# Local attention of a fused transformer kernel: queries and keys turned in later slots, rotated ones held in three buffers

## The chip, the cores and the metric
The kernel runs on one core of one Trainium2 chip. The metric is the device time of one execution in microseconds (us); the median of three runs stands for the kernel. The engines are named as the profile names them: PE (TensorE matmul) and PEld (its weight loads), DVE (VectorE), ACT (ScalarE), POOL (GpSimd) and SP (SyncE).

## The reference, cut to what matters
Four layers of cross attention and feed-forward follow each other on a tensor of 8 batches, 256 positions and 128 channels. The change lies in the feed-forward block of layer 0, which has two depths, each with a local attention:

```python
h = shift_token(x)
q, k, v = split(h @ wqkv)                 # 8 heads of 64
q, k = l2norm(q) * qs, l2norm(k) * ksc
q, k = rotary_xpos(q, k)                  # q*cos*scale + rotate_half(q)*sin*scale, k alike
o = local_attention(q, k, v)              # keys of the own window of 64 and the one before
x = x + o @ wo
```

Everything else (layers 0 to 3, their cross attentions and expert blocks) is the same before and after.

## The kernel before, in words
`local_phase` runs once for each depth. A batch `b` has two tiles of 128 tokens (`t` = 0, 1) and 8 heads, handled as four pairs. There is a global row of slots, from -13 to 39, and pair `u` = 4`b` + `c` is scored in slot `u`. Each engine walks the slots in order and does in each slot a fixed list of jobs; the table of constants at the head of the function says in which slot, relative to a batch's first pair, each step of the two tiles falls. So the slots repeat every four: what happens to batch `b` in slot `j` happens to batch `b` + 1 in slot `j` + 4. A batch's cycle below is four such slots, called slot 0 to 3 by their number modulo 4.

The steps for the queries and keys of one tile are:
- MAKE: PE multiplies into the PSUM banks `bankq` and `bankk` (L1731); ACT copies them to `raw` (L1819), and in the first two batches squares them too.
- ROTATE: DVE makes three products, of cosines into `rotating[...]` (L1881) and of sines into `swapped` (L1885, L1886); POOL squares `raw` (L1668).
- JOIN: POOL adds `swapped` to the rotated ones (L1674).
- MEASURE: DVE sums the squares (L1897), and for the second tile ACT takes roots (L1837). INVERT: DVE (L1903, L1905).
- DIVIDE: POOL multiplies by the inverse norms (L1688).
- TURN: PE transposes the rotated and divided tile into the same banks `bankq` and `bankk`, eight transposes (L1742); ACT copies the keys to `kT` (L1829) and DVE the queries to `qT` (L1912).

VALUE (L1762, L1844) makes the values and OUT (L1771, L1919) projects the result. Within a slot PE does: scores (L1699), MAKE, TURN, transposes of the probabilities of pair `j` - 2 (L1754), VALUE, OUT, weighing of pair `j` - 3 (L1709). DVE does: reciprocal (L1852), a copy of turned probabilities (L1858), the masking and maximum of pair `j` (L1868), ROTATE, MEASURE, INVERT, the copy to `qT`, OUT. ACT does: the other copy of turned probabilities (L1793), the copy of the weighed output (L1800), four exponentials (L1805), the copies to `raw`, the copy to `kT`, the roots, the copy of the values. POOL does: squares, JOIN, two normalising products of pair `j` - 1 (L1678, L1680), DIVIDE.

`qT` and `kT` have two buffers, by `b % 2`. A copy into them for batch `b` therefore waits until the last pair of batch `b` - 2 has been scored, and that pair's slot is 4`b` - 5:

```python
if b >= 2:
    dve.wait_ge(a.scored, CH * (b - 1))
```

The rotated tiles have two buffers also, the tensors `m.h` and `m.o`. DVE's ROTATE of batch `b` waits for the TURN of batch `b` - 2 (L1876). The banks `bankq` and `bankk` are shared by MAKE and TURN: `free_qk` holds the waits that PE makes before it writes them again.

Of the kernel before, what the change touches and what calls it, by code (L numbers as in the profile page):

```python
# [15 lines left out]
P = 128  # L16
# [6 lines left out]
QT = S // P  # L23
# [6 lines left out]
WIDE = 64  # L30
# [70 lines left out]
def each(ap, n):  # L101

    return ap.unsqueeze(len(ap.shape)).broadcast_to([*ap.shape, n])
# [280 lines left out]
def wide(ap):  # L384

    return ap[:, :, :].rearrange("p t c -> p (t c)")
# [1250 lines left out]
def local_phase(nc, m, name, w, y, turn_cos, turn_sin, fetch=None):  # L1637

    CH, W = CHUNKS_L0F, CHUNKS_L0F * P
    h = WIDE // 2  # L1640
    MAKE, ROTATE, MEASURE, JOIN = (-13, -12), (-12, -11), (-10, -9), (-10, -9)
    INVERT, DIVIDE, TURN, VALUE, OUT = (-8,), (-7, -6), (-6, -3), (-3, -2), (8, 11)
    with Phase(nc, name) as ph:
        a = Bands(ph)
        fetch_sync(ph, fetch)
        nth = lambda b, t: QT * b + t + 1
        bankq, bankk, bankv = (m.pG[:, n, :] for n in range(3))
        rotating = [wide(r).rearrange("p (t a n) -> p t a n", t=QT, n=W) for r in (m.h, m.o)]
        swapped = m.key_mask[:, :].bitcast(F32).rearrange("p (t a n) -> p t a n", t=QT, n=W)
        first, second = slice(0, P), slice(P + WIDE, 3 * P)  # L1650
        prob = lambda u: m.prob[:, u % 3, :, :]
# [3 lines left out]
        def by_head(ap):  # L1655
            return ap.rearrange("p a (h d) -> p a h d", d=WIDE)

        @ph.block.gpsimd
        def _(pool):
            pool.memset(m.prob[:, :, :, P:P + WIDE].rearrange("p u i n -> p (u i) n"), 0.0).then_inc(a.blanked, 1)  # L1660
            for j in a.slots:
                at = a.tile_at(j, ROTATE)
                if at is not None and at[0] >= a.START:
                    b, t = at
                    pool.wait_ge(a.taken_raw, nth(b, t))
                    pool.wait_ge(a.summed, nth(b - 1, t))
                    raw = m.raw[:, t].rearrange("p a n -> p (a n)")
                    pool.tensor_tensor(m.squares[:, t, :], raw, raw, ALU.mult).then_inc(a.squared, 1)  # L1668
                at = a.tile_at(j, JOIN)
                if at is not None:  # L1670
                    b, t = at
                    pool.wait_ge(a.rotated, nth(b, t))
                    here = rotating[b % 2][:, t]
                    pool.tensor_tensor(here, here, swapped[:, t], ALU.add).then_inc(a.joined, 1)  # L1674
                u = j - 1
                if a.is_pair(u):
                    pool.wait_ge(a.reversed, u + 1)
                    pool.tensor_tensor(prob(u)[:, :, first], prob(u)[:, :, first],  # L1678
                                       each(m.inverse[:, u % 3, :, 0], P), ALU.mult)
                    pool.tensor_tensor(prob(u)[:, :, second], prob(u)[:, :, second],  # L1680
                                       each(m.inverse[:, u % 3, :, 1], P + WIDE), ALU.mult).then_inc(a.normed, 1)
                at = a.tile_at(j, DIVIDE)
                if at is not None:
                    b, t = at
                    pool.wait_ge(a.inverted, b + 1)
                    pool.wait_ge(a.joined, nth(b, t))
                    heads = rotating[b % 2][:, t].rearrange("p a (h d) -> p (a h) d", d=WIDE)
                    pool.tensor_tensor(heads, heads, each(m.inv_norm[:, t, :], WIDE), ALU.mult).then_inc(a.divided, 1)  # L1688

        @ph.block.tensor  # L1690
        def _(pe):
# [23 lines left out]
            for j in a.slots:  # L1715
                if a.is_pair(j):
                    b, c = a.where(j)
                    if c == 0:
                        pe.wait_ge(a.taken_q, nth(b, 1))
                        pe.wait_ge(a.taken_k, nth(b, 1))  # L1720
                    if j > 0:
                        pe.wait_ge(a.topped, 4 * j)
                    scores(j)
                at = a.tile_at(j, MAKE)
                if at is not None:
                    b, t = at
                    for taken in free_qk:
                        pe.wait_ge(*taken)
                    tokens = m.hT[:, b * S + t * P:b * S + (t + 1) * P]
                    for n, bank in enumerate((bankq, bankk)):  # L1730
                        last = pe.matmul(bank, tokens, w["wqkv"][:, n * W:(n + 1) * W], start=True, stop=True)  # L1731
                    last.then_inc(a.made_qk, 1)
                    free_qk = ((a.taken_raw, nth(b, t)),)
                at = a.tile_at(j, TURN)
                if at is not None:
                    b, t = at
                    for taken in free_qk:
                        pe.wait_ge(*taken)
                    pe.wait_ge(a.divided, nth(b, t))
                    for n, bank in enumerate((bankq, bankk)):  # L1740
                        for c in range(CH):
                            last = pe.transpose(bank[:, c * P:(c + 1) * P], rotating[b % 2][:, t, n, c * P:(c + 1) * P],  # L1742
                                                m.k["ident"])
                    last.then_inc(a.turned_qk, 1)
                    free_qk = ((a.taken_q, nth(b, t)), (a.taken_k, nth(b, t)))
                u = j - 2
                if a.is_pair(u):
                    pe.wait_ge(a.normed, u + 1)
                    if u > 0:
                        pe.wait_ge(a.first_copied, u)  # L1750
                        pe.wait_ge(a.second_copied, u)
                    for i in range(2):
                        for block in range(3):
                            last = pe.transpose(m.pT[:, i, block * P:(block + 1) * P],  # L1754
                                                prob(u)[:, i, block * P:(block + 1) * P], m.k["ident"])
                    last.then_inc(a.turned, 1)
                at = a.tile_at(j, VALUE)
                if at is not None:
                    b, t = at
                    if free_v is not None:  # L1760
                        pe.wait_ge(*free_v)
                    pe.matmul(bankv, m.hT[:, b * S + t * P:b * S + (t + 1) * P], w["wqkv"][:, 2 * W:3 * W], start=True,  # L1762
                              stop=True).then_inc(a.made_v, 1)
                    free_v = (a.taken_v, nth(b, t))
                at = a.tile_at(j, OUT)
                if at is not None:
                    b, t = at
                    pe.wait_ge(*free_v)
                    pe.wait_ge(a.weighed_out, CH * (b + 1))
                    for c in range(CH):  # L1770
                        last = pe.matmul(bankv[:, 0:C], m.oT[:, b % 2, c, t * P:(t + 1) * P],  # L1771
                                         w["wo"][:, c * C:(c + 1) * C], start=c == 0, stop=c == CH - 1)
                    last.then_inc(a.projected, 1)
                    free_v = (a.added, nth(b, t))
                u = j - 3
                if a.is_pair(u):
                    b, c = a.where(u)
                    pe.wait_ge(a.first_copied, u + 1)
                    pe.wait_ge(a.second_copied, u + 1)
                    pe.wait_ge(a.taken_v, nth(b, 1))  # L1780
                    if u > 0:
                        pe.wait_ge(a.weighed_out, u)
                    weigh(u)
# [63 lines left out]
        def _(dve):  # L1847
            for j in a.slots:
# [23 lines left out]
                if turn is not None:  # L1872
                    b, t = turn
                    dve.wait_ge(a.taken_raw, nth(b, t))
                    if b >= 2:
                        dve.wait_ge(a.turned_qk, nth(b - 2, t))  # L1876
                    qk, out, sw = by_head(m.raw[:, t]), by_head(rotating[b % 2][:, t]), by_head(swapped[:, t])
                    at = slice(t, 4, 2)
                    cos = turn_cos[:, at, :].unsqueeze(2).broadcast_to([P, 2, L0F_HEADS, WIDE])
                    sin = turn_sin[:, at, :].unsqueeze(2).broadcast_to([P, 2, L0F_HEADS, WIDE])  # L1880
                    dve.tensor_tensor(out, qk, cos, ALU.mult)  # L1881
# [7 lines left out]
                if at is not None:  # L1889
                    b, t = at  # L1890
# [9 lines left out]
                if at is not None:  # L1900
                    b = at[0]
# [5 lines left out]
                if at is not None:  # L1907
                    b, t = at
# [6 lines left out]
                if at is not None:  # L1915
                    b, t = at
                    dve.wait_ge(a.projected, nth(b, t))
                    here = y[:, b * QT + t, :]
# [1162 lines left out]
```

## Time and profile before

| | us |
|---|---|
| median of 3 runs | 2705.88 |
| lowest and highest of them | 2700.48, 2706.79 |
| the profiled execution, its own time | 2693.54 |
| its span from first to last instruction | 2691.8 |
| first scores of the second depth to its last stalled copy | 600.76 to 728.03 |

The span is one execution. Positions in it (like 683.15) are microseconds from its start. The granted clock of TensorE is a share of full speed (2.4 GHz); its mean over the span is 0.872.

### The profile page before, as it was taken

The page shows a single profiled execution, that of the slowest core. Times are in us where ns is not written, and L with a number is a line of the kernel's source. Part 1 is how long each engine was busy: PE and PEld are TensorE (multiplying, and loading weights), DVE is VectorE, ACT ScalarE, POOL GpSimd, SP SyncE. Part 2 cuts the span into 40 slices and gives each one's busy share as a digit, 9 for nine tenths or more (in the row PEclk, how much of TensorE's full clock was granted, in tenths as well). Part 3 has the DMA queues.
Part 4 walks back from the last instruction along what each step waited for, and adds up shares of the span by engine and source line. Part 5 has one row for each costly group of instructions (what it writes and reads, how often), then busy time and mean ns, then how long its engine had stood idle before and what let it go on. Part 6 is the DMA issues. An engine that isn't in the chain of part 4 may idle for free. (4 is left out here: it accounts for less than half of the span.)

```text
span 2691.8 us, 41906 instructions
## 1 busy us (share of the span) xinstructions
PE 2024.8 (75%) x14328; PEld 1256.2 (47%) x14329; DVE 1507.6 (56%) x3591; ACT 1222.6 (45%) x2855; POOL 1103.1 (41%) x1086
## 2 busy tenths in 40 slices
PE   3892588757874888769369958499999999649837
PEld 1442256525652232347247734256666666425425
DVE  5666776467655777434565443445555555567533
ACT  1562368336741566613124322266666666414412
POOL 2320786049711333044100034166767676435222
PEclk7896799869986799979779878699999999869958
DMA  5730000020002432012110012300000000033102
GB/s 144 84 37 6 1 1 1 1 95 1 1 1 51 81 47 40 13 44 57 42 53 1 1 57 64 102 19 1 1 1 1 1 1 1 1 36 47 18 25 60
DMA packets 80028, 83.71 MB, mean 31 GB/s; under 512 B 13984, under 2 KB 75168, under 8 KB 78784
## 3 DMA queue, kind: packets, MB, share of 16 engines
q1 hardware_dynamic: 67568, 59.82, 11.4%
q0 software_dynamic: 10528, 20.44, 2.3%
q8 instruction: 121, 1.98, 0.3%
q10 hardware_dynamic: 1728, 0.79, 0.2%
q14 instruction: 83, 0.68, 0.1%
HBM read 42.39 MB, written 19.05 MB: 23 GB/s over the span
## 5 line engine op out<-in xcount | busy, mean ns | idle before, releaser
L2282 POOL TENSOR_SCALAR L3x_prob<-L3x_prob,L3x_inverse 128x512 f32<-128x512 f32 x256 | 396.2, 1567 | 183.2 <-DVE L3x_inverse L2460 183.2
L2422 DVE CUSTOM_DVE_ANT_0 L3x_prob<-L3x_pS,L3x_mask_now 128x512 f32<-128x512 f32 x256 | 166.0, 686 | 147.8 <-PE L3x_pS L2290 147.8
L2367 ACT ACTIVATE L3x_prob<-L3x_prob,L3x_row_top 128x512 f32<-128x512 f32 x256 | 183.1, 716 | 73.0 <-DVE L3x_row_top L2422 73.0
L922 DVE TENSOR_REDUCE L1x_row_top<-L1x_pS 128x2 f32<-128x1024 f32 x128 | 155.1, 1223 | 61.5 <-PE L1x_pS L737 61.1
L866 ACT ACTIVATE L1x_prob_by_key<-L1x_pX 128x512 f32<-128x512 f32 x256 | 146.0, 597 | 89.4 <-PE L1x_pX L744 85.5
L2303 PE MATMUL L3x_pT<-const,L3x_prob 128*128 128x128 f32 x1024 | 136.8, 277 | 11.0 <-POOL L3x_prob L2282 11.0
L2290 PE MATMUL L3x_pS<-L3x_kT,L3x_qT 64*128 64x512 f32 x512 | 128.7, 621 | 0.0
L2303 PEld LDWEIGHTS L3x_pT<-const,L3x_prob 128*128 128x128 f32 x1024 | 115.2, 142 | 25.7 <-POOL L3x_prob L2282 15.0
L2359 PE MATMUL L3x_pO<-L3x_probT,L3x_v 128*64 128x256 f32 x1024 | 125.6, 388 | 0.7 <-ACT L3x_o_turned L2408 0.7
L1805 ACT ACTIVATE L0f_prob<-L0f_prob,L0f_row_top 128x128 f32<-128x128 f32 (+1 forms) x256 | 106.5, 422 | 38.4 <-DVE L0f_row_top L1868 37.8
L2429 DVE COPY L3x_probT<-L3x_pT 128x512 f32<-128x512 f32 x128 | 88.5, 692 | 39.3 <-PE L3x_pT L2303 39.1
L744 PE MATMUL L1x_pX<-L1x_query_stack,L1x_key_stack 53*128 53x256 bf16 x512 | 97.3, 283 | 16.8 <-DMA L1x_key_stack<-key_mask 13.2
L1731 PE MATMUL L0f_pG<-fw,hT 128*128 128x512 f32 x128 | 78.0, 740 | 42.2 <-DVE L0f_qT L1912 18.5
L737 PE MATMUL L1x_pS<-L1x_key_stack,L1x_query_stack 51*128 51x512 bf16 x256 | 98.3, 427 | 10.9 <-DMA L1x_key_stack<-key_mask 8.3
L922 DVE TENSOR_REDUCE L0x_row_top<-L0x_pS 128x2 f32<-128x1024 f32 x64 | 78.0, 1223 | 43.8 <-PE L0x_pS L737 43.1
L2782 ACT ACTIVATE L3f_prob_by_key<-L3f_pX 128x512 f32<-128x512 f32 x96 | 53.8, 595 | 104.8 <-PE L3f_pX L2656 102.4
L541 PE MATMUL W_pS<-const,xn 128*128 128x128 f32 x112 | 25.2, 418 | 98.5 <-DVE xn L429 98.5
L866 ACT ACTIVATE L0x_prob_by_key<-L0x_pX 128x512 f32<-128x512 f32 x128 | 73.2, 596 | 56.3 <-PE L0x_pX L744 55.8
L2359 PEld LDWEIGHTS L3x_pO<-L3x_probT,L3x_v 128*64 128x64 f32 x1024 | 68.5, 137 | 39.8 <-issue 12.2
L752 PE MATMUL L1x_pO<-L1x_prob_by_key,L1x_value_ones 128*9 128x256 f32 x1024 | 83.0, 400 | 1.1 <-ACT xn L860 1.1
L2290 PEld LDWEIGHTS L3x_pS<-L3x_kT,L3x_qT 64*128 64x128 f32 x512 | 44.6, 188 | 79.2 <-issue 79.2
L1868 DVE CUSTOM_DVE_ANT_0 L0f_prob<-L0f_pS,fw 128x128 f32<-128x128 f32 (+1 forms) x256 | 67.2, 318 | 23.2 <-PE L0f_pS L1699 23.2
(504 smaller groups left out, 5301.7 us busy)
## 6 DMA issues: line engine op xcount, KB each, us to landing
L0x_key_stack<-xw SPq DMA_DIRECT2D x48, 128.0 KB
L1x_key_stack<-xw SPq DMA_DIRECT2D x96, 64.0 KB
L3f_stacks<-L3f_qk_part SPq DMA_DIRECT2D x96, 64.0 KB
fw<-in_f_L3f SPq DMA_DIRECT2D x1, 4483.5 KB
fw<-in_f_L1f POOLq DMA_DIRECT2D x1, 4359.0 KB
fw<-in_f_L0f POOLq DMA_DIRECT2D x1, 3890.0 KB
fw<-in_f_L2f SPq DMA_DIRECT2D x1, 3460.0 KB, 11.7
L0x_query_stack<-xw SPq DMA_DIRECT2D x42, 64.0 KB
```

The lines of the kernel that those rows point to most:

```text
L737: return pe.matmul(m.pS[:, j % 2, t * SK:(t + 1) * SK], m.qS[at:at + rows, b % 3, a.chunk(h), t * P:(t + 1) * P], m.kS[at:at + rows, b % 3 ...
L744: return pe.matmul(m.pX[:, c // 2, c % 2 * S:(c % 2 + 1) * S], m.kS[at:at + rows, b % 3, a.chunk(h), c * P:(c + 1) * P], m.qS[at:at + rows ...
L866: act.activation(m.prob[:, n % 8, 2 * half:2 * half + 2, :], m.pX[:, half, :].rearrange("p (c n) -> p c n", n=S), ACT.Exp).then_inc(a.expe ...
L922: dve.tensor_reduce(m.top[:, g % 3, at:at + 2], m.pS[:, j % 2, :].rearrange("p (t k) -> p t k", k=SK), AX_X, ALU.max, negate=True).then_in ...
L1805: act.activation(prob(j)[:, i, part], prob(j)[:, i, part], ACT.Exp, scale=-1.0, bias=m.top[:, j % 3, i, t:t + 1], accum_out=m.total[:, j % ...
L2282: pool.tensor_scalar(prob(u, h, t), prob(u, h, t), m.inverse[:, u % 2, h, t:t + 1], None, ALU.mult).then_inc(a.normed, 1)
L2290: last = pe.matmul(m.pS[:, 2 * t + h, :], m.qT[at:at + WIDE, u % 3, t * P:(t + 1) * P], m.kT[at:at + WIDE, u % 3, :], start=True, stop=True)
L2303: last = pe.transpose(m.pT[:, half, (c * QT + t) * P:(c * QT + t + 1) * P], prob(u, h, t)[:, at:at + P], m.k["ident"])
L2359: last = pe.matmul(m.pO[at:at + WIDE, 0:S], m.v[:, p % 5, t, at:at + WIDE], probT(p, h)[:, t, :], start=t == 0, stop=t == KT - 1)
L2367: act.activation(prob(u, h, t), prob(u, h, t), ACT.Exp, scale=-1.0, bias=m.top[:, u % 2, h, t:t + 1], accum_out=m.total[:, u % 2, h, t:t + ...
L2422: dve.tensor_tensor_reduce(prob(u, h, t), m.pS[:, 2 * t + h, :], m.mask_now[:, b % 2, :], -1.0, 3.0e38, ALU.add, ALU.min, accum_out=m.top[ ...
L2429: dve.tensor_copy(probT(u, h)[:, 2:4, :], turned_half(1)).then_inc(a.high_copied, 1)
```

## The change
Two things are done. The constant TURN goes from (-6, -3) to (-3, -2): the first tile of a batch is turned three slots later than before, the second one slot later; both are now turned four slots behind their own division. The jobs of a slot stay of the same kind: TURN falls into the slots 1 and 2 before and after, but in slot 1 it is now the first tile's and in slot 2 the second's, of one and the same batch. And the rotated tiles get a third buffer, the tensor `m.sel`, which nothing else uses in this phase; ROTATE of batch `b` waits for the TURN of batch `b` - 3.

```diff
-    INVERT, DIVIDE, TURN, VALUE, OUT = (-8,), (-7, -6), (-6, -3), (-3, -2), (8, 11)
+    INVERT, DIVIDE, TURN, VALUE, OUT = (-8,), (-7, -6), (-3, -2), (-3, -2), (8, 11)
...
-        rotating = [wide(r).rearrange("p (t a n) -> p t a n", t=QT, n=W) for r in (m.h, m.o)]
+        rotating = [wide(r).rearrange("p (t a n) -> p t a n", t=QT, n=W) for r in (m.h, m.o, m.sel)]
...
-                    here = rotating[b % 2][:, t]
+                    here = rotating[b % 3][:, t]
...
-                    heads = rotating[b % 2][:, t].rearrange("p a (h d) -> p (a h) d", d=WIDE)
+                    heads = rotating[b % 3][:, t].rearrange("p a (h d) -> p (a h) d", d=WIDE)
...
-                            last = pe.transpose(bank[:, c * P:(c + 1) * P], rotating[b % 2][:, t, n, c * P:(c + 1) * P],
+                            last = pe.transpose(bank[:, c * P:(c + 1) * P], rotating[b % 3][:, t, n, c * P:(c + 1) * P],
...
-                    if b >= 2:
-                        dve.wait_ge(a.turned_qk, nth(b - 2, t))
-                    qk, out, sw = by_head(m.raw[:, t]), by_head(rotating[b % 2][:, t]), by_head(swapped[:, t])
+                    if b >= 3:
+                        dve.wait_ge(a.turned_qk, nth(b - 3, t))
+                    qk, out, sw = by_head(m.raw[:, t]), by_head(rotating[b % 3][:, t]), by_head(swapped[:, t])
```

## Rows read from the trace of the kernel before

**Rows 1.** The page's first line.

```profile
span 2691.8 us, 41906 instructions
```

**Rows 2.** Waits, 255 to 475 us: engine, line, releaser: us, times, longest.

```profile
DVE L0f_qT L1912 <- PE L0f_pS L1699: 23.6, 6, 4.6
ACT L0f_kT L1829 <- PE L0f_pS L1699: 23.0, 6, 4.7
```

**Rows 3.** Timeline, DVE, second depth: start, us, line, [idle before and releaser].

```profile
618.25 0.69 DVE L1912 COPY L0f_qT<-L0f_pG 128x512 f32<-128x512 f32 x1 [4.07 <-PE L0f_pS L1699]
...
665.38 0.69 DVE L1912 COPY L0f_qT<-L0f_pG 128x512 f32<-128x512 f32 x1 [4.55 <-PE L0f_pS L1699]
...
687.40 0.69 DVE L1912 COPY L0f_qT<-L0f_pG 128x512 f32<-128x512 f32 x1 [2.92 <-PE L0f_pS L1699]
...
711.06 0.69 DVE L1912 COPY L0f_qT<-L0f_pG 128x512 f32<-128x512 f32 x1 [4.56 <-PE L0f_pS L1699]
```

**Rows 4.** Timeline, PE, second depth: TURN of slot 2 and the scores.

```profile
659.50 1.06 PE L1742 MATMUL L0f_pG<-const,h 128*128 128x128 f32 x8 [2.99 <-POOL h L1688]
664.45 0.82 PE L1699 MATMUL L0f_pS<-L0f_kT,L0f_qT 64*128 64x128 f32 x8
...
683.15 1.06 PE L1742 MATMUL L0f_pG<-const,o 128*128 128x128 f32 x8 [2.82 <-POOL o L1688]
686.46 0.82 PE L1699 MATMUL L0f_pS<-L0f_kT,L0f_qT 64*128 64x128 f32 x8
692.41 0.82 PE L1699 MATMUL L0f_pS<-L0f_kT,L0f_qT 64*128 64x128 f32 x8
697.43 0.82 PE L1699 MATMUL L0f_pS<-L0f_kT,L0f_qT 64*128 64x128 f32 x8
```

**Rows 5.** Busy us (count) by engine, granted clock: the phase, one cycle of POOL.

```profile
688.50:710.52 22.02, 19.20 (x146) 14.04 (x146) 16.22 (x52) 15.17 (x49) 20.39 (x16) 0.92 0.01 2
...
547.50:762.00 214.50, 161.51 (x1140) 106.95 (x1142) 145.37 (x429) 130.20 (x410) 150.61 (x108) 0.88 0.09 31
```

**Rows 6.** Waits of POOL, 688.5 to 710.5 us.

```profile
POOL L0f_squares L1668 <- ACT L0f_raw L1819: 1.6, 1, 1.6
```

**Rows 7.** PE alone in two slots' second parts: us, busy, granted clock.

```profile
659.40:664.40 5.00, 4.90 (x28) 0.66 0.00 0
683.10:686.40 3.30, 3.25 (x28) 1.00 0.00 0
```

**Rows 8.** Timeline, all engines: a ROTATE beside POOL's work.

```profile
699.59 1.42 DVE L1881 TENSOR_TENSOR o<-L0f_raw,xw 128x1024 f32<-128x1024 f32 x1
...
699.89 1.60 POOL L1678 TENSOR_TENSOR L0f_prob<-L0f_prob,L0f_inverse 128x256 f32<-128x256 f32 x1
...
701.45 1.27 POOL L1680 TENSOR_TENSOR L0f_prob<-L0f_prob,L0f_inverse 128x384 f32<-128x384 f32 x1
...
701.96 1.31 DVE L1886 TENSOR_TENSOR key_mask<-L0f_raw,xw 128x512 f32<-128x512 f32 x1
```

**Rows 9.** Durations by tile, ns, min/median/max, first and last start.

```profile
L1678 POOL TENSOR_TENSOR L0f_prob<-L0f_prob,L0f_inverse x64: 602/614/1597, 321.6 to 757.8; 128x256 f32<-128x256 f32 x64
L1680 POOL TENSOR_TENSOR L0f_prob<-L0f_prob,L0f_inverse x64: 817/829/1811, 323.2 to 758.4; 128x384 f32<-128x384 f32 x64
```

**Rows 10.** Durations by tile, DVE's products, the same columns.

```profile
L1886 DVE TENSOR_TENSOR key_mask<-L0f_raw,xw x32: 678/1306/2823, 268.9 to 702.0; 128x512 f32<-128x512 f32 x32
...
L1881 DVE TENSOR_TENSOR h<-L0f_raw,xw x16: 1161/1444/1880, 267.2 to 677.4; 128x1024 f32<-128x1024 f32 x16
```

**Rows 11.** Timeline, 572 to 603 us: the way to the second depth's first scores.

```profile
576.50 3.78 PE L1731 MATMUL L0f_pG<-fw,hT 128*128 128x512 f32 x4 [5.16 <-DVE L0f_qT L1912]
...
587.62 1.80 DVE L1881 TENSOR_TENSOR h<-L0f_raw,xw 128x1024 f32<-128x1024 f32 x1 [1.58 <-PE L0f_pG L1742]
...
595.12 1.97 PE L1742 MATMUL L0f_pG<-const,o 128*128 128x128 f32 x8 [6.75 <-DVE L0f_qT L1912]
...
600.76 0.82 PE L1699 MATMUL L0f_pS<-L0f_kT,L0f_qT 64*128 64x128 f32 x8
```

## The prediction on record
> **What bounds the kernel now.** The span is 2691.8 us [rows 1]; the edit touches only the two local attentions, about 214 us each, so I read those stretches and left the rest. I first took the busy time by engine: in the second depth's phase PE was busy 161.51 us, POOL 150.61, DVE 145.37 and ACT 130.20 of 214.50 [rows 5]. The reader should see that four engines are each busy for well over half and none is full: the order of the slots, not one engine, sets the pace.
>
> Then the waits. DVE's copy to `qT` waited six times for the scores of L1699, 23.6 us, and ACT's copy to `kT` six times, 23.0 us, in the first depth alone [rows 2]; the timeline shows the same stall in the second depth, 4.07, 4.55, 2.92 and 4.56 us [rows 3]. The code says why. The first tile of batch `b` is turned in slot 4`b` - 6, but its buffer in `qT` is free only after the scores of slot 4`b` - 5. So in slot 2 both DVE and ACT stand still until PE has finished the rest of that slot and started the next. What PE is late with in that slot is the third thing to read: its TURN waited 2.99 or 2.82 us for POOL's division, which is one slot behind it [rows 4].
>
> The timeline then gives the rhythm. From stall to stall, 618.25 to 711.06, there are four cycles in 92.81 us; 665.38 to 687.40 is 22.02 [rows 3], and the other three are near 23.6. The short one is the one whose slot 2 ran with the clock granted in full: from TURN to the next scores it took 683.15 to 686.46, 3.31 us, at 1.00; the other 659.50 to 664.45, 4.95 us, at 0.66 [rows 4, 7]. The slow passage costs 1.64 us.
>
> **The change, part by part.** No instruction is added: the same 256 transposes, 32 + 32 copies and 96 products, and four fewer waits, since `b >= 3` replaces `b >= 2` for two tiles in two depths; I count zero. `m.sel` has the shape of `m.h`, so the products into it are the same instructions, and the buffer costs nothing.
>
> *The scored wait.* With the first tile turned in slot 4`b` - 3 and the second in 4`b` - 2, the scores of slot 4`b` - 5 are two and three slots old. The stall of both engines goes, and so does PE's wait for POOL's division, now four slots old. What is late next? I walk the ring that is left. In slot 2 PE's TURN of the second tile writes the banks of slot 1's TURN, so it waits for DVE's `qT` copy, which is at the end of DVE's slot 1, behind a ROTATE. From there: TURN to the scores of slot 3, 3.31 us at full clock [rows 4]; slot 3 and slot 0, each as 692.41 to 697.43, 5.02 us, so 10.04 [rows 4]; scores of slot 1 to the start of its ROTATE, 697.43 to 699.59, 2.16; the ROTATE, 699.59 to 703.27 (701.96 + 1.31), 3.68 [rows 4, 8]; the copy, 0.69 [rows 3]. Sum 3.31 + 10.04 + 2.16 + 3.68 + 0.69 = 19.9 us for a cycle; with the slow passage of slot 2, 21.5.
>
> *POOL as the next bound.* POOL was busy 20.39 us of a cycle of 22.02 and had one hole of 1.6 us [rows 5, 6]. So 20.4 is a floor as its work runs now. But DVE and POOL stretch each other. DVE's products take 1.16 us (L1881) and 0.68 (L1886, and L1885 the same) when alone, and 1.42 and 1.31 beside POOL; POOL's L1678 takes 0.61 alone and 1.60 beside the ROTATE, L1680 0.83 and 1.27, at most 1.81 [rows 8 to 10]. Starts and ends alternate there: they seem to take turns. In the hole of 1.6 us a part of a ROTATE ran for free; once POOL is always fed, that part blocks it too, by about one such stretch, 1.81 - 0.83 = 0.98. Then a cycle is 20.39 + 0.98 = 21.4 us. The Trainium skill, "SBUF — State Buffer", section "SBUF: two separate sides", says that VectorE with two SBUF inputs and a GpSimd operation that reads SBUF contend for a shared port pair under an exclusive lock, the loser blocked for the whole instruction. By that rule the cycle would be 22.6 us (rival C), by the rows alone 21.4; the trace agrees with it in kind, with 0.61 against 1.60 us.
>
> There is one more unknown in the ring. Whether DVE's first product is issued before or after POOL's squares end decides whether its last product stands behind a division: L1886 then took up to 2.82 us in place of 1.31 [rows 8, 10], 1.5 more. So the ring lies between 19.9 and 19.9 + 1.64 + 1.5 = 23.0, and POOL's floor between 20.4 and 21.4. PE's gap before slot 2's TURN (end of the scores to the end of the `qT` copy) stays about as long as it was, so I expect the slow passage to come back in some of the cycles. I take 21.7 us: above POOL's 21.4, and a little for a passage or an order that goes badly. Four cycles are then 86.8 in place of 92.81: 6.0 us. The first cycle of a depth, with its stall of 4.07 us [rows 3], I count like the 23.6 ones: 1.9 us.
>
> *The start of each phase.* PE's MAKE of batch 2 stood 5.16 us behind the `qT` copy of batch 0's first tile, because the banks held a TURN [rows 11]. That TURN is now later, so this wait goes. The second such wait, 6.75 us before 595.12, is for a `qT` copy behind a ROTATE [rows 11]; it moves to the TURN of batch 0's second tile and stays. DVE's ROTATE also no longer waits 1.58 us for a TURN [rows 11]. DVE itself has some 4 us of work between those points that is not saved, so I bound the earlier first scores between 3.3 and 6.7 us (5.16 + 1.58) and take 5.2.
>
> *The end.* Batch 7's second tile is turned one slot later, among slots with nothing but pairs, +1.06 us for its eight transposes [rows 4]; the last stall, behind which nothing is made any more, gives about as much back, for the 0.69 us copy [rows 3] and what follows it leave DVE's way. I count zero for the two, with 1 us to each side.
>
> Sum for a depth: 5.2 + 1.9 + 6.0 = 13.1 us; for two, 26.2. Against the profiled execution that is 2693.54 - 26.2 = 2667.3; that execution was 12.3 us under the median, so for the median 2705.88 - 26.2 = 2679.7, say **2680 us**.
>
> **Rivals.**
> - A, the forecast: stalls gone, cycle 21.0 to 22.3. Chance 0.45. Its own range, by 4 x 1.3 + 1.3 = 6.5 us between its ends for a depth: 2673 to 2686.
> - B, the ring wins: POOL's stretches shrink, as its work falls elsewhere against the ROTATE, and the clock holds. Cycle 19.9 to 20.6; at 19.9 four cycles give 92.81 - 79.6 = 13.2, the first 3.7, the start 6: 22.9 a depth, 2660. For it: PE has short gaps only. Against: POOL's 20.39 busy. Chance 0.18.
> - C, full exclusion: POOL's cycle without stretches is 20.39 - 2 x (0.98 + 0.44) = 17.55 us, DVE's two ROTATEs alone 2 x (1.16 + 0.68 + 0.68) = 5.04 [rows 5, 8 to 10]; never at once makes 22.6. Four cycles give 2.4, the first 1.0, the start 3.3 (its lower bound): 6.7 a depth, 2692.5. Against: a cycle of 22.02 with a hole was measured. For: the slow clock of slot 2 leads to nearly the same figure. Chance 0.22. The Trainium skill's page on SBUF, the section named above, is the rule behind this rival.
> - D, the stall only changes its name: PE's TURN in slot 2 waits for the copy behind a stretched ROTATE, slow clock each time, cycles of 23.0 to 23.4. Left is little more than the start: 2695 to 2705, no change that can be told. Chance 0.09.
> - E, slower: both ROTATEs of a cycle run with each product behind a POOL operation, as at the start, where one and the copy took 587.62 to 595.12, 7.5 us, so 6.8 without the copy [rows 3, 11]. The ring is then 19.9 + 3.1 = 23.0, and the ROTATE of slot 0 pushes the maxima of slot 1 by up to the same 3.1: 26.1. Four cycles lose 11.6, the first 2.5, the start gives 5.2: 8.9 a depth, 2724. It decides from a cycle of 24.3 on, where five cycles lose what the start gives (5 x 24.3 = 92.81 + 23.6 + 5.2). For it: POOL loses its hole, and a late POOL meets ROTATE with its longest operations. Against: in that case POOL gets time to catch up. Chance 0.06.
>
> **How the numbers follow.** About 0.3%, 8 us, is what a measurement of this kernel can tell from no change. A, B and C are all faster by more: 0.85. D is the same, 0.09, and E slower, 0.06. The range takes in B's 2660 and C's 2692.5, with a little for the spread of the median: 2658 to 2695; it leaves out E and most of D.
>
> **What would show it.** L1912 and L1829 no longer wait for L1699. PE's TURN waits for L1912 or for `raw`, not for L1688. The stalled cycles shrink to 21 to 22.3 us; POOL's hole before L1668 shrinks or goes, and its waits for L1852 too. Scores of the first pair come some 5 us earlier after the phase's start. If POOL's busy time in a cycle falls under 20, B was nearer; if L1885 and L1886 have medians near 2 us, E. The prediction is wrong if a new wait of 2 us and more a cycle stands at PE's TURN together with a clock near 0.66 in every slot 2.

## The result, and the profile after

The changed kernel took 2683.3 us in the median of six runs (2679.8 to 2688.8); the kernel before, in six runs of both series, 2706.3 (2698.1 to 2706.9). The ratio is 0.9934, with a 95% interval of 0.9919 to 0.9949: 18 us faster (14 to 22). The two medians alone differ by 23 us; the ratio with its interval is what is used below. A second series, beside other kernels, gave 0.9903 (0.9878 to 0.9929), 26 us. The forecast was 26 us, from 2705.9 to 2680, with a range of 2658 to 2695.

The head of the page of the changed kernel, span and busy time (answers to [rows 1]):

```profile
span 2682.6 us, 41900 instructions
## 1 busy us (share of the span) xinstructions
PE 2037.4 (76%) x14328; PEld 1263.5 (47%) x14329; DVE 1524.2 (57%) x3591; ACT 1224.0 (46%) x2855; POOL 1105.1 (41%) x1086
```

Next its waits in the second depth, first DVE's longest three, then PE's and POOL's (engine, line, releaser: us, times, longest):

```profile
DVE L0f_prob L1868 <- PE L0f_pS L1699: 22.6, 21, 3.0
DVE xn L1919 <- PE L0f_pG L1771: 17.0, 13, 3.7
DVE h L1881 <- ACT L0f_squares L1821: 9.9, 2, 6.4
```

```profile
PE L0f_pG L1742 <- DVE L0f_qT L1912: 22.0, 6, 9.5
```

```profile
POOL L0f_prob L1678 <- DVE L0f_inverse L1852: 23.6, 14, 2.7
POOL L0f_squares L1668 <- ACT L0f_raw L1819: 11.5, 4, 3.9
```

The stalls of [rows 2, 3] are gone: no wait of L1912 or L1829 for L1699 is left, where there had been twelve of DVE. In their place PE's TURN waits for the query copy, 22.0 us in this depth, of which 9.5 stand ahead of the first scores. Of POOL's holes those ahead of the squares have halved (22.4 us before, 11.5 now), those ahead of the normalising products have stayed (23.1 and 23.6). DVE waits longer for the scores than before (11.8 us, now 22.6).

The starts of the scores cut each depth into stretches. The table is worked out from PE's timeline of each profile: the start counts from the phase's first MAKE (261.42 and 547.54 before, 261.35 and 537.00 after), the last column is the sum of both depths against before.

| kernel, depth | start to scores 0 | scores 0 to 3 | four cycles, 3 to 19 | 19 to 23 | 23 to 31 | faster, both depths |
|---|---|---|---|---|---|---|
| before, 1st | 52.96 | 16.38 | 92.82 | 16.97 | 27.39 | |
| before, 2nd | 53.22 | 16.55 | 92.81 | 16.98 | 27.39 | |
| changed, 1st | 49.04 | 15.35 | 93.29 | 15.64 | 26.55 | |
| changed, 2nd | 49.61 | 15.09 | 89.75 | 19.15 | 26.55 | 13.5 |

Three things stand in it. The phases give back 13.5 us, half of the 26.2 forecast for them. Most of that, 7.5 of 13.5, comes before the first scores. And the four cycles, each of which had held a stall, are no shorter in the first depth and 3.1 us shorter in the second; but there the stretch behind them is longer by 2.2. From scores 3 to 23 both depths of the changed kernel take the same 108.9 us, where before both took 109.8. So all these cycles together gave 0.9 us a depth. The single cycles of the second depth are 20.86, 22.70, 26.73 and 19.46 us, where before they were 22.0 or about 23.6. Here are PE's granted clock and every engine's busy time in the last three (us, PE, PEld, DVE, ACT, POOL, clock):

```profile
622.56:645.26 22.70, 19.26 (x143) 13.28 (x141) 19.88 (x54) 16.69 (x53) 22.70 (x18) 0.92 0.00 1
645.26:671.99 26.73, 20.49 (x150) 14.43 (x148) 22.30 (x54) 16.38 (x52) 24.62 (x16) 0.87 0.00 1
671.99:691.45 19.46, 18.31 (x151) 12.87 (x149) 16.32 (x54) 16.18 (x52) 14.17 (x11) 1.00 0.01 3
```

In the long cycle DVE is busy 22.30 us with 54 instructions, in the short one 16.32 with as many. POOL is busy 24.62 and 14.17 us, but with 16 and 11 instructions, as one cycle's work runs over into the next. The timeline shows the place. These are rows of the long cycle, all engines:

```profile
655.48 2.24 POOL L1668 TENSOR_TENSOR L0f_squares<-L0f_raw 128x1024 f32<-128x1024 f32 x1
...
655.90 1.86 DVE L1903 TENSOR_SCALAR L0f_norm<-L0f_inv_norm 128x32 f32<-128x32 f32 x1
...
658.46 0.61 POOL L1678 TENSOR_TENSOR L0f_prob<-L0f_prob,L0f_inverse 128x256 f32<-128x256 f32 x1 [0.73 <-DVE L0f_inverse L1852]
...
659.71 1.22 DVE L1881 TENSOR_TENSOR h<-L0f_raw,xw 128x1024 f32<-128x1024 f32 x1
659.81 2.88 POOL L1688 TENSOR_TENSOR sel<-sel,L0f_inv_norm 128x1024 f32<-128x1024 f32 x1
...
660.86 2.38 DVE L1885 TENSOR_TENSOR key_mask<-L0f_raw,xw 128x512 f32<-128x512 f32 x1
...
662.65 2.78 POOL L1674 TENSOR_TENSOR h<-h,key_mask 128x1024 f32<-128x1024 f32 x1
663.16 2.82 DVE L1886 TENSOR_TENSOR key_mask<-L0f_raw,xw 128x512 f32<-128x512 f32 x1
665.91 0.68 DVE L1912 COPY L0f_qT<-L0f_pG 128x512 f32<-128x512 f32 x1
...
666.64 1.97 PE L1742 MATMUL L0f_pG<-const,o 128*128 128x128 f32 x8 [4.41 <-DVE L0f_qT L1912]
```

DVE's ROTATE meets POOL's DIVIDE and JOIN, 2.88 and 2.78 us here, in place of the short normalising products of [rows 8]. It is DVE that is late, not POOL: POOL stood idle 0.73 us for DVE's reciprocal (L1852), had its normalising products done at 659.85, as the ROTATE began, and so had the DIVIDE next. L1885 takes 2.38 us and L1886 2.82, for 0.68 alone; even the tiny bound of the norms, L1903, takes 1.86 beside the squares. The ROTATE lasts 6.3 us from start to end (659.71 to 665.98) in place of 3.7. PE stands 4.41 us at the second TURN, and after it the clock is low. The clock in the passage from second TURN to scores, in the three cycles:

```profile
640.40:645.20 4.80, 4.74 (x28) 0.68 0.00 0
666.60:671.90 5.30, 5.26 (x28) 0.60 0.00 0
688.10:691.40 3.30, 3.30 (x28) 1.00 0.02 5
```

The slow passage of [rows 4, 7], 4.95 us at 0.66, has stayed in two of the three cycles (4.80 and 5.30 us); it is 3.30 where the clock was granted in full. Finally the start of the second depth, PE's first late TURN and the first scores (against [rows 11]):

```profile
580.68 1.97 PE L1742 MATMUL L0f_pG<-const,h 128*128 128x128 f32 x8 [9.50 <-DVE L0f_qT L1912]
586.61 0.82 PE L1699 MATMUL L0f_pS<-L0f_kT,L0f_qT 64*128 64x128 f32 x8
```

The wait of 5.16 us at MAKE is gone, and the one of 6.75 us at the TURN has grown to 9.50.

### The profile page after: what moved, and what is told of

It is laid out like the page before. It is cut to its first block and busy times, and to the rows that moved or that the text cites. A ratio compares the mean times of both kernels' runs of the same rounds, so it can differ in the third digit from the quotient of the medians.

```text
span 2682.6 us, 41900 instructions
## 1 busy us (share of the span) xinstructions
PE 2037.4 (76%) x14328; PEld 1263.5 (47%) x14329; DVE 1524.2 (57%) x3591; ACT 1224.0 (46%) x2855; POOL 1105.1 (41%) x1086
## 5 line engine op out<-in xcount | busy, mean ns | idle before, releaser
L1731 PE MATMUL L0f_pG<-fw,hT 128*128 128x512 f32 x128 | 82.2, 775 | 26.8 <-ACT L0f_squares L1821 17.4
```

## The experiments

Ratios are against the kernel before, on the same chip; the gains in the phases are from the starts of the scores, as in the table above, both depths together. Each expectation names its own theory A; most often it is that the cycles are held by the ring from the query copy through the second TURN and by POOL and DVE stretching each other. The changed kernel was run beside the first four experiments only. Where a later one is compared with it, the comparison goes over two ratios, each against the kernel before.

**The changed kernel again.** No edit.

> The changed kernel once more, to see which of its features recur. In its first profile both phases gave 13.5 us back against the profile of before (first scores of the first pair 3.9 and 3.6 us earlier after the phase's start, five cycles of scores only 0.9 us shorter in sum, the tail 0.8). Theory A (the gain is made at the start of each phase, and the cycles have a new ring through the second TURN): the same here, cycles of unequal length from 19 to 27 us with a mean near 22. Theory B (the first profile caught unlucky cycles, the ring is really 20 to 21.7 us): the four cycles from the scores of pair 3 to those of pair 19 sum to under 88 us in both depths.

Ratio 0.9903 (0.9878 to 0.9929). The phases gain 13.9 us, and the pattern recurs to within 0.2 us a cycle, with the depths exchanged: four cycles of 21.06, 22.77, 26.75 and 19.45 us in the first depth (90.03), of 22.26, 26.76, 19.45 and 24.82 in the second (93.29). With the stretch behind them it is 109.2 and 108.9 us again. So the unequal cycles are the kernel's, not a bad execution's, and theory B falls. In these four depths there are two patterns, and which of them a depth falls into differs by execution.

**The third buffer alone.**

```diff
-    INVERT, DIVIDE, TURN, VALUE, OUT = (-8,), (-7, -6), (-3, -2), (-3, -2), (8, 11)
+    INVERT, DIVIDE, TURN, VALUE, OUT = (-8,), (-7, -6), (-6, -3), (-3, -2), (8, 11)
```

> Three buffers for the rotated tiles, TURN as before (-6, -3). Theory A: the third buffer only removes a wait of DVE's ROTATE for a TURN, 0.2 to 1.6 us in a few places, so 0 to 3 us faster than before, and the twelve stalls of the query copy stay near 4 us each. Rival (the buffer is what helps at the start of the phase): the first scores come more than 2 us earlier, and the whole is 5 us or more faster.

Ratio 0.9992 (0.9973 to 1.0010), the phases 1.3 us faster; first scores after 52.05 and 52.07 us, 1 us earlier. The buffer by itself is worth nothing that can be told. The late TURN with two buffers was not tried; by the code it would stand still for good: DVE's second ROTATE of a batch would wait there for a TURN that waits for a copy queued behind that ROTATE.

**The wait for the scores alone.** In the kernel before, three buffers for `qT` and `kT`:

```diff
-        self.qT = sb("qT", [P, 2, CHUNKS_L0F, S])
+        self.qT = sb("qT", [P, 3, CHUNKS_L0F, S])
...
-                    if b >= 2:
-                        dve.wait_ge(a.scored, CH * (b - 1))
+                    if b >= 3:
+                        dve.wait_ge(a.scored, CH * (b - 2))
```

> The kernel before, with TURN at (-6, -3) and two buffers for the rotated tiles, but three for the turned ones (qT and kT): this takes the wait for the scores away alone and leaves PE's wait for POOL's division and the bank order. Theory A (cycles are held by a ring on PE, the stall was only part of it): the stalls of L1912 and L1829 go, the phase's start stays as it was (first scores 53 us after the phase's start), the cycles shrink by less than 2 us each, and the kernel gains 0 to 12 us. Rival (the stalled 4 us were on the path in full): cycles near 20 us, 30 us or more faster than before.

Ratio 0.9946 (0.9925 to 0.9966), the phases 5.5 us faster. Waits of the second depth, DVE's for PE's TURN and PE's at the TURN:

```profile
DVE L0f_qT L1912 <- PE L0f_pG L1742: 2.1, 2, 1.1
```

```profile
PE L0f_pG L1742 <- DVE L0f_qT L1912: 14.3, 3, 6.8
PE L0f_pG L1742 <- POOL h L1688: 9.9, 3, 4.4
```

The stalls are gone and the four cycles sum to 91.28 and 92.23 us in place of 92.8: eight of the twelve waits of some 4 us lay in them, and they gave 2.1 us for these, over both depths. For all twelve, 47 us of DVE's waits, the phases gave the 5.5. As with the changed kernel one cycle of each depth is near 27 us (27.03, 26.63) and its neighbours are 20.7. So within the phases nearly all of the stall was slack that DVE and ACT had anyway. The whole runs gained 15 us, more than the phases show; what lies outside them is taken up below.

**POOL's work cut.** In the changed kernel the two normalising products take one column of each head, so the probabilities stay unnormalised.

```diff
-                    pool.tensor_tensor(prob(u)[:, :, first], prob(u)[:, :, first],
-                                       each(m.inverse[:, u % 3, :, 0], P), ALU.mult)
-                    pool.tensor_tensor(prob(u)[:, :, second], prob(u)[:, :, second],
-                                       each(m.inverse[:, u % 3, :, 1], P + WIDE), ALU.mult).then_inc(a.normed, 1)
+                    one = slice(0, 1)
+                    pool.tensor_tensor(prob(u)[:, :, one], prob(u)[:, :, one],
+                                       each(m.inverse[:, u % 3, :, 0], 1), ALU.mult).then_inc(a.normed, 1)
```

> The changed kernel with POOL's two normalising products (L1678, L1680) cut to one column of each head, so the probabilities are not normalised: this leaves out 5.4 us of POOL's work in a cycle, the part that alternates with ROTATE. Theory A (POOL's work and its stretching of ROTATE hold the cycle up, directly and through the query copy): the ROTATE products L1885 and L1886 mostly fall to 0.7 us, the cycles shrink to 19 or 20 us, and the two phases lose 20 us or more against the changed kernel. Rival (the clock or PE's own order holds the cycle): cycles stay near 22 us and under 8 us is gained.

Ratio 0.9862 (0.9835 to 0.9889). The phases are 34.9 us faster than before and 21.4 faster than the changed kernel. The cycles are 21.7, 20.11, 20.11 and 20.11 us. Its PE timeline, the second TURN and the scores of slot 3 in two cycles (line numbers are one less here, and the wait stands in brackets):

```profile
653.39 1.09 PE L1741 MATMUL L0f_pG<-const,o 128*128 128x128 f32 x8 [1.81 <-DVE L0f_qT L1911]
656.74 0.82 PE L1698 MATMUL L0f_pS<-L0f_kT,L0f_qT 64*128 64x128 f32 x8
...
673.50 1.09 PE L1741 MATMUL L0f_pG<-const,sel 128*128 128x128 f32 x8 [1.81 <-DVE L0f_qT L1911]
676.85 0.82 PE L1698 MATMUL L0f_pS<-L0f_kT,L0f_qT 64*128 64x128 f32 x8
```

Its second ROTATE's last product on DVE, with POOL's DIVIDE beside it:

```profile
669.95 2.35 POOL L1687 TENSOR_TENSOR h<-h,L0f_inv_norm 128x1024 f32<-128x1024 f32 x1
670.46 2.38 DVE L1885 TENSOR_TENSOR key_mask<-L0f_raw,xw 128x512 f32<-128x512 f32 x1
```

All durations of that product (ns, min/median/max):

```profile
L1885 DVE TENSOR_TENSOR key_mask<-L0f_raw,xw x32: 678/688/2823, 270.7 to 670.5; 128x512 f32<-128x512 f32 x32
```

From 656.74 to 676.85 is 20.1 us, and PE's TURN waits for the query copy in each cycle. So the ring that the prediction walked is real, and it is what is left when POOL is light. Its length of 19.9 us agrees in part by luck: scores to ROTATE take 1.9 us in place of 2.2, and the ROTATE 4.2 in place of 3.7, as its last product still meets a DIVIDE, 2.38 us, though the median of that product falls from 1.31 to 0.69. So POOL's work, by itself and through ROTATE, costs the changed kernel 2 to 3 us a cycle. The run does not part POOL's own length from the stretching, as it takes both away.

**TURN at the end of PE's slot.**

```diff
-                at = a.tile_at(j, TURN)
...
                 u = j - 2
...
                     weigh(u)
+                at = a.tile_at(j, TURN)
...
```

> The changed kernel with PE's TURN moved to the end of PE's slot, behind the transposes of the probabilities, VALUE, OUT and the weighing. PE then reaches its wait for slot 1's query copy with that slot's other work done. Theory A (the ring runs from the query copy through TURN and then 2.4 us of other PE work to the next scores): the passage from TURN to the scores of slot 3 falls from 3.3 or 5.0 us to about 1, the four middle cycles sum to under 86 us instead of 89.8 and 93.3, and the kernel gains 8 to 16 us more than the changed one. Rival (POOL sets the pace): the wait moves to PE's wait for POOL's products or to POOL with no hole, and 0 to 4 us are gained.

Ratio 0.9978 (0.9963 to 0.9994): 12 us slower than the changed kernel, and the phases gain 4.8 us in place of 13.5. The passage from the second TURN to the scores did fall, to 1.0 us (623.24 to 624.26). But the cycles sum to 92.80 and 93.93 us, where the changed kernel had 93.29 and 89.75, and the wait has turned round. DVE's and PE's in the second depth:

```profile
DVE L0f_qT L1912 <- PE L0f_pG L1780: 18.5, 9, 3.0
```

```profile
PE L0f_pT L1742 <- DVE L0f_probT L1858: 14.3, 11, 3.4
```

DVE now waits for TURN, and PE for DVE's copy of turned probabilities, which stands behind it in the next slot. The tail, scores 23 to 31, is 3.0 us longer (29.55); in each slot behind a TURN PE waits 0.85 us there for ACT's copy of turned probabilities, and how much of the 3.0 that is was not tried. My expectation was wrong: one ring was opened and another wait took its place.

**Squares on ACT.** `START = 8` in `Bands`: ACT squares all batches from the banks.

> The changed kernel with the squares of all batches made by ACT from the banks, as it was for the first two, and none by POOL: POOL loses 3.8 us of work in a cycle, ACT gains 2.3 us. Theory A (POOL's work holds the cycle): 5 to 20 us faster than the changed kernel, with ROTATE products nearer to their lone durations. Rival (ACT's exponentials and copies to raw are on the ring, as TURN of slot 1 waits for raw): same or slower, cycles of 23 us or more.

Ratio 0.9941 (0.9921 to 0.9961), the phases 12.2 us faster than before: no gain on the changed kernel. From scores 3 to 23 it takes 106.1 and 106.4 us, 2.7 less than the changed kernel, with three of the cycles at 22.2 to 22.6. From scores 0 to 3 it takes 18.9 us, 3.6 more. PE waits for ACT's squares at MAKE 16.3 us and at TURN 11.8 in the second depth. So POOL's relief is there, and it is paid back by ACT, which empties the banks, at the start. The rival was right about the sum, not about its cycles of 23 us and more.

**Filler for the clock.** Six matmuls ahead of the second tile's TURN, whose results are not used:

```diff
+                at = a.tile_at(j, TURN)
+                if at is not None and at[1] == 1:
+                    pe.wait_ge(*free_v)
+                    for _ in range(WARMERS):
+                        pe.matmul(bankv[:, 0:S], m.k["ident"], m.hT[:, 0:S], start=True, stop=True)
```

> The changed kernel with six matmuls of 128x256 by the identity into a free part of the values' bank ahead of the second tile's TURN: PE works in the gap in which it waits for the query copy, and the result is not used. Theory C (the slow clock of that passage, granted 0.66, costs 1.6 us in most cycles): the passage from TURN to the scores is 3.3 us in all cycles, and 4 to 12 us are gained. Theory A alone: the clock may hold, but the ring is set by ROTATE and POOL, and the sum of the cycles changes by under 4 us.

Ratio 0.9951 (0.9933 to 0.9968), the phases 10.9 us faster than before, 2.6 less than the changed kernel. The clock in two passages:

```profile
645.00:648.30 3.30, 3.30 (x29) 1.00 0.00 0
691.60:694.90 3.30, 3.30 (x29) 1.00 0.00 0
```

It held, and the passages took 3.3 us. The four cycles sum to 90.05 and 90.07 us, and the long one, 25.75 us at full clock for its passage, is the third in both depths. The depths of the changed kernel in which it is the third sum to 89.75 and 90.03: like against like nothing is gained. From scores 3 to 23 it is 109.0 us, with 108.9 without filler. In the tail the filler costs 2.6 us (29.19). It also runs past the wait that it fills:

```profile
643.80 0.68 DVE L1918 COPY L0f_qT<-L0f_pG 128x512 f32<-128x512 f32 x1
645.03 1.04 PE L1748 MATMUL L0f_pG<-const,h 128*128 128x128 f32 x8
```

The copy ends at 644.48, the TURN starts 0.55 us later. So the slow clock does not make the long cycle, and the fast one brought no gain here; what it would bring without the filler's own time no run shows.

**The two together**, TURN last and squares on ACT.

> Both changes together: TURN at the end of PE's slot, and all squares by ACT. Theory A: the two gains mostly add, 12 to 25 us faster than the changed kernel. Rival: one of them is void, and this equals the better one alone.

Ratio 1.0015 (0.9998 to 1.0033). The cycles sum to 98.73 and 95.05 us, slower than before, and the whole cannot be told from before. Neither of the two theories had this. Both edits load the way from the banks through ACT, which may be the reason; no run parts it.

**The query copy ahead of ROTATE.** In DVE's list the copy to `qT` moves from behind INVERT to ahead of ROTATE.

```diff
+                at = a.tile_at(j, TURN)
...
+                    dve.tensor_copy(m.qT[:, b % 2, :, t * P:(t + 1) * P],
+                                    bankq.rearrange("p (c n) -> p c n", n=P)).then_inc(a.taken_q, 1)
                 turn = a.tile_at(j, ROTATE)
...
-                at = a.tile_at(j, TURN)
...
```

> The changed kernel with DVE's copy to qT moved ahead of ROTATE and MEASURE in DVE's slot. PE's second TURN then waits for a copy that stands behind no product. Theory A (the ring runs through ROTATE of slot 1, the copy, and the second TURN; the product stretching is paid on that ring): PE's waits of L1742 for L1912, 9 to 12 us a phase after the start, go; the four middle cycles sum to under 86 us, and it is 8 us or more faster than the changed kernel. Rival (DVE or POOL as such sets the pace, and the ring only shows it): the waits move to L1868 and L1754, the sum stays at 88 us or more, and under 4 us are gained.

Ratio 0.9912 (0.9894 to 0.9930), the phases 21.9 us faster than before, 8.4 more than the changed kernel. PE waits for the copy (now L1877) at TURN only once in the second depth, 2.7 us, and once at MAKE, 5.5 us, both at the start. What else PE waits for:

```profile
PE L0f_pT L1754 <- DVE L0f_probT L1858: 10.5, 10, 4.7
...
PE L0f_pT L1754 <- POOL L0f_prob L1680: 6.0, 4, 2.2
```

The cycles are 27.52, 18.60, 21.34 and 21.34 us, 88.8 in sum. From scores 3 to 23 it is 107.4 us, 1.5 less a depth than the changed kernel; the other 5.4 us of the 8.4 come ahead of scores 3. Both theories are half right: the ring is cut and a little comes with it, but the sum stays over 88 us, as the rival had it, and a cycle with both ROTATEs behind POOL's long operations is still there, 27.5 us. Its second ROTATE, DVE's timeline:

```profile
612.79 1.89 DVE L1889 TENSOR_TENSOR o<-L0f_raw,xw 128x1024 f32<-128x1024 f32 x1
614.61 2.38 DVE L1893 TENSOR_TENSOR key_mask<-L0f_raw,xw 128x512 f32<-128x512 f32 x1
616.91 2.82 DVE L1894 TENSOR_TENSOR key_mask<-L0f_raw,xw 128x512 f32<-128x512 f32 x1
```

**The start as before.** TURN of batches 0 and 1 in the old slots, of the others in the new ones:

```diff
+    def turned_at(self, slot):
+        at = self.tile_at(slot, (-6, -3))
+        if at is not None and at[0] < 2:
+            return at
+        at = self.tile_at(slot, (-3, -2))
+        return at if at is not None and at[0] >= 2 else None
```

> The changed kernel, but with TURN of batches 0 and 1 in the slots of before (-6, -3); batches 2 to 7 are turned in the late slots. Theory A (most of what the change gives comes from the start of each phase, where MAKE of batch 2 no longer waits for the copy of batch 0's first tile): first scores 52 to 53 us after the phase's start instead of 49, and 6 to 10 us of the gain are lost, so 0.996 to 0.998 of before. Rival (the start owes nothing to the late TURN): first scores stay at 49 us and the gain stays whole.

Ratio 0.9941 (0.9918 to 0.9965); the phases gain 14.1 us, as much as in the changed kernel. The two depths differ: the first gains 3.0 us, the second 11.2, and its cycles sum to 88.80 where the first has 96.04. The first scores come after 53.03 and 50.40 us, in part as late as before, but the scores of pair 3 follow 12.33 us later, in place of 15.1 to 15.4. So the two stretches together take 65.4 and 62.7 us, against 64.4 and 64.7 with all batches late, and 69.3 and 69.8 before. Theory A is wrong here. The late TURN of batches 0 and 1 moves work from ahead of the first scores to behind them and gives nothing that shows by the scores of pair 3. This kernel differs from the one with the third buffer alone only in the TURNs of batches 2 to 7, and of these only that of batch 2's first tile lay ahead of scores 3, in slot 2; with it gone from there, scores 0 to 3 take 12.3 us in place of 16.7. The stall alone is not it: with three buffers for `qT` and `kT`, and the TURN still in slot 2, they took 17.4 and 16.4. What else goes with that TURN (its transposes, PE's wait for the division) was not parted.

**DIVIDE one slot later**, with two buffers for the inverse norms.

```diff
-    INVERT, DIVIDE, TURN, VALUE, OUT = (-8,), (-7, -6), (-3, -2), (-3, -2), (8, 11)
+    INVERT, DIVIDE, TURN, VALUE, OUT = (-8,), (-6, -5), (-3, -2), (-3, -2), (8, 11)
...
-                    if b > 0:
-                        act.wait_ge(a.divided, nth(b - 1, 1))
+                    if b > 1:
+                        act.wait_ge(a.divided, nth(b - 2, 1))
```

> The changed kernel with DIVIDE one slot later (-6, -5) and two buffers for the inverse norms, so that no division of 1.9 us is queued on POOL in slot 1, beside the second ROTATE. Theory A (the long cycles are those in which L1885 and L1886 stand behind DIVIDE and JOIN, 2.4 and 2.8 us): cycles of 26.7 us go, the four cycles sum to under 87 us, 5 to 15 us faster than the changed kernel. Rival (POOL's total work counts, not which of its operations meets ROTATE): the sum stays at 90 us or more, no gain.

Ratio 0.9882 (0.9856 to 0.9908), 14 us faster than the changed kernel in its first series; the interval of its second (0.9878 to 0.9929) overlaps this one. The profiled execution, 2682.1 us, is far above the median, 2669.2, so it may not show what the others did. In it the cycles are even, 23.1 to 23.6 us, and sum to 92.7: the cycle of 26.7 us is gone, the short one too. The phases gain 18.1 us, 4.6 more than the changed kernel, of which 3.5 come ahead of scores 3; from there to scores 23 it is 108.4 us, only 0.5 less a depth. In the second ROTATE of three cycles in four, L1885 stands behind a JOIN (2.83 us) and L1886 is free (0.68). Theory A had the place of the long cycle right; for the sum of the cycles the rival was right. An even cycle is not a shorter one.

**Both.** DIVIDE one slot later and the copy first.

> Both of the last two together, the copy to qT ahead of ROTATE and DIVIDE one slot later. Theory A: the sum of the four cycles nears 82 us, what the kernel with light work on POOL had (20.1 us a cycle); 15 us or more faster than the changed kernel. Rival: no better than the better of the two, since what is left is POOL's own 17 to 18 us and the products of DVE that take turns with it.

Ratio 0.9882 (0.9861 to 0.9902); the phases gain 26.1 us, 12.6 more than the changed kernel. Of the versions that leave nothing out this is the best in the phases: first scores after 45.66 and 44.44 us, where the changed kernel has 49.0 and 49.6. Its cycles still sum to 92.31 and 91.30, not to the 82 of theory A. In whole runs it is no better than DIVIDE later alone, as the rival had it. The changed kernel's second series overlaps its interval, its first (0.9919 to 0.9949) does not.

## Why the prediction was right, and where it was not

*The stalls and their cause.* Right: the twelve waits for the scores are gone, and so is PE's wait for POOL's division in slot 2. The code's slots explained them.

*The next ring.* Right: PE's TURN waits for L1912, as the section on what would show it had said, and with a light POOL the kernel runs at 20.1 us on that ring. That the walk gave 19.9 is in part luck, as two of its terms are off in opposite ways.

*The start, 5.2 us.* It came to 3.9 and 3.6 in the first profile, inside its range of 3.3 to 6.7, and the first cycle, given 1.9, to 1.0 and 1.5. But the step behind it, that MAKE's wait of 5.16 us would go and be gain, is not what gives the 5 us of the two together: with the TURNs of batches 0 and 1 in their old slots the scores of pair 3 come at about the same time (65.4 and 62.7 us, against 64.4 and 64.7). The wait at the TURN took it over (6.75 to 9.50 us).

*The four cycles, 6.0 us.* This is the term that failed. It was 21.7 us a cycle; measured were 23.3 and 22.4 in one profile, 22.5 and 23.3 in the other, so the term is -0.5, 3.1, 2.8 and -0.5 us, 1.2 on the mean, and with the stretch to scores 23 taken in 0.8. The prediction took POOL's busy time plus one stretched product as the bound, one steady cycle for all. POOL's busy time stayed as it was, 82.35 us in the second depth's four cycles against 82.52 before, but POOL did not become always fed: 7.4 us of the 89.75 it stood idle. The waits of the two engines for each other stayed, and the ring's term for the ROTATE, 3.7 us, was 6.3 in the long cycle. What runs is a pattern of unequal cycles: a ROTATE that starts late meets DIVIDE and JOIN, that cycle takes 26.7 us, and the next 19.45. That is the stretching of rival E, for one ROTATE in a row of cycles, with DVE late in place of POOL. Rival E's cycle of 26.1 for all of them never came, and its sign did not either: the medians of L1885 and L1886 are 1.10 and 1.31 us as before. That POOL's work makes the excess over the ring of 20.1 us is shown by the run with a light POOL; that the long cycle makes it is not, for in the profile with DIVIDE later the long cycle is gone and the sum stays (108.4 us from scores 3 to 23, against 108.9). The prediction's own sign of being wrong came by half: the new wait at TURN is 2.3 and 2.6 us a cycle in the two depths, but one of the three passages read had the clock in full.

*Rival C's cycle*, 22.6 us from the rule that the two never work at once, is nearer to the mean of the four measured, 22.9, than the forecast's 21.7. The Trainium skill, "SBUF — State Buffer", section "SBUF: two separate sides", says that the loser blocks for the whole instruction. The trace agrees: L1885, 0.68 us alone, takes 2.38 beside a DIVIDE and ends 0.55 us behind it, and L1903, 0.17 us elsewhere, takes 1.86 beside the squares and ends with them. That the sum of both engines' work is a strict floor is not shown: the changed kernel had four cycles in 89.75 us, 22.4 each, and with the copy first 88.8, 22.2.

*The end, 0.* Scores 23 to 31 gave 0.84 us in each depth. Scores 19 to 23 gave 1.3 in one and took 2.2 in the other; they belong to the cycles' pattern, as said above.

*The sum.* The phases moved by 13.5 and 13.9 us in the two profiles, half of 26.2. By the ratios whole runs gained 18 and 26. So the total came near the forecast by luck, in spite of its largest term and not because of it: 4 to 12 us lie outside the stretches of the table. The profiles do not show them. There the spans shrank by 9.2 and 5.3 us, less than the phases, so the rest of the changed kernel took 4.3 and 8.6 us more than in the profile of before. Over all fourteen profiles of this document that rest, the span less both phases up to scores 31, takes 2276 to 2288 us; before has 2278, near the low end, and its profiled execution lay 12.3 us under the median of the first series. One part of the rest, from scores 31 of the first depth to the first MAKE of the second, was 79.6 us before and 75.5 to 78.5 in the thirteen others, 75.8 and 77.3 in the changed kernel. Whether the kernel's change acts outside the phases, or the executions merely differ, stays open. How a depth falls into one pattern or the other stays open too.

## What to carry to other kernels

A wait that stands in the trace twelve times with 4 us is worth only what the next ring leaves of it: take it away alone, with a buffer, and see; here the phases gave 5.5 us for 47 us of waits. Where two engines take turns at a resource, don't take the busier one's time for the cycle: it had holes here, and stretched the ring of the others. Sum cycles until a pattern closes before you call them shorter: four cycles of one depth seemed 3 us shorter, and the stretch behind them gave two of these back. And a long cycle that goes need not shorten the row: with DIVIDE later it went, and the sum of the cycles stayed. The order of jobs within a slot counts beside the slots: the query copy ahead of the products gave the phases another 8 us.

## What the runs showed of the hardware that I had not expected

A small operation is stretched as much as a large one: the DVE bound of 128x32 elements (L1903) took 1.86 us in place of 0.17 beside a POOL product of 128x1024, and L1885, of 128x512, 2.38 in place of 0.68: 1.7 us more each. The long and the short cycle repeated between two executions to 0.05 us (26.73, 26.75, 26.75, 26.76 us; 19.44 to 19.46), the others to 0.2, so a pattern that looks like noise is the schedule's own. And PE's clock was granted at 1.00 in both passages read with matmuls in the gap ahead; without them two of three had 0.60 and 0.68.
